# Expert heads of a transformer stack: half a shared unit ahead of the last stage's ranks, its down products behind the loop, and the second transpose amid the first up products

**Trace summary.** How to read it: one execution, slowest core, us unless ns; L and a number is a source line. 1 busy time by engine, 2 the same in 40 slices (tenths; PEclk the granted TensorE clock), 3 DMA queues, 4 the chain that set the end, 5 groups by cost and what they waited for, 6 DMA issues and landing times.

```text
span 696.4 us, 13179 instructions
## 1 busy us (share of the span) xinstructions
PE 632.4 (91%) x5198; PEld 475.4 (68%) x5198; DVE 475.7 (68%) x983; ACT 332.6 (48%) x555; POOL 228.6 (33%) x201
## 2 busy tenths in 40 slices
PE   5999888999999999889999998879999999889992
PEld 4755455667565766679987565666667757589992
DVE  6588767768775766475655889787656556766562
ACT  3377644224666565233722677636655551423330
POOL 4000011001436363526750000114464652077751
PEclk9999998999999999999999999999999999989996
DMA  8400000006002212001349000000113020112102
GB/s 329 185 1 2 1 1 0 1 1 272 1 2 63 59 35 63 1 31 35 50 128 432 1 2 1 1 1 1 41 24 93 1 62 2 61 38 45 52 31 102
DMA packets 7645, 39.26 MB, mean 56 GB/s; under 512 B 1937, under 2 KB 2289, under 8 KB 6161
## 3 DMA queue, kind: packets, MB, share of 16 engines
q1 hardware_dynamic: 5216, 33.57, 14.0%
q0 software_dynamic: 2368, 4.85, 3.1%
HBM read 33.86 MB, written 5.08 MB: 56 GB/s over the span
## 4 chain that ended last, share of the span: by engine, by line
PE 67%; DVE 16%; issue 5%; ACT 4%; POOL 4%; DMA 2%; DVEq 0%; SPq 0%; POOLq 0%; ACTq 0%
PE banks L1993 6%; PE banks L948 5%; PE banks L936 5%; PE banks L513 4%; PE banks L197 4%; PE banks L455 4%; PE banks L198 3%; PE banks L199 3%; PE banks L985 3%; PE banks L2004 3%; DVE work L740 2%; PE banks L1754 2%; PE banks L1428 2%; PE banks L1745 2%; POOL work L1129 2%
## 5 line engine op out<-in xcount | busy, mean ns | idle before, releaser
L1129 POOL TENSOR_TENSOR work<-work 128x512 f32<-128x512 f32 x64 | 86.0, 1354 | 115.6 <-ACT work L1093 115.6
L740 DVE TENSOR_REDUCE work<-banks 128x2 f32<-128x512 f32 x128 | 84.5, 688 | 24.2 <-PE banks L455 17.8
L286 POOL TENSOR_TENSOR ln_rstd<-ln_var_eps,minus_half_and_newton 128x4 f32<-128x4 f32 x16 | 17.2, 1076 | 174.2 <-DVE ln_var_eps L252 165.5
L948 PE MATMUL banks<-work 128*64 128x256 f32 x512 | 64.1, 388 | 4.0 <-ACT work L1093 3.5
L936 PEld LDWEIGHTS banks<-work_split 64*128 64x128 f32 x768 | 47.7, 186 | 12.6 <-issue 8.7
L948 PEld LDWEIGHTS banks<-work 128*64 128x64 f32 x512 | 32.8, 136 | 32.5 <-ACT work L1093 16.4
L936 PE MATMUL banks<-work_split 64*128 64x256 f32 x768 | 54.2, 287 | 0.2
L1187 DVE TENSOR_TENSOR work_split<-banks,work_split 128x512 fp32r<-128x512 f32 x32 | 22.0, 686 | 44.1 <-ACT work_split L1073 43.9
L1093 ACT ACTIVATE work<-work,small_operands 128x1024 f32<-128x1024 f32 x32 | 36.8, 1150 | 28.6 <-DVE work L1199 28.1
L1199 DVE SCALAR_TENSOR_TENSOR work<-banks,score_floor,raw_b 128x1024 f32<-128x1024 f32 x32 | 39.6, 1278 | 11.5 <-PE banks L936 11.5
L1093 ACT ACTIVATE work<-work 128x1024 f32<-128x1024 f32 x32 | 33.9, 1058 | 26.4 <-DVE work L1203 25.6
(11 more groups left out here) (335 smaller groups left out, 1509.8 us busy)
## 6 DMA issues: line engine op xcount, KB each, us to landing
raw_b<-in_wf SPq DMA_DIRECT2D x1, 6528.0 KB, 23.9
raw_a<-in_wf SPq DMA_DIRECT2D x1, 4632.0 KB, 13.5
raw_b<-reciprocal_rows SPq DMA_DIRECT2D x6, 512.0 KB, 6.0
raw_a<-reciprocal_rows SPq DMA_DIRECT2D x6, 512.0 KB, 6.5
raw_a<-in_wf SPq DMA_DIRECT2D x1, 2048.0 KB, 13.2
raw_b<-in_wb SPq DMA_DIRECT2D x1, 2048.0 KB, 17.4
raw_a<-in_wb SPq DMA_DIRECT2D x1, 2048.0 KB, 8.1
raw_b<-in_sel SPq DMA_DIRECT2D x2, 512.0 KB, 6.6
```

Source lines behind the costliest of these rows:

```text
L740: nc.vector.tensor_reduce(a_nm[:, t:t + 2, j], bank(7 - n % 2).rearrange("p (e k) -> p e k", e=2), AX.X, ALU.max, negate=True).then_inc(A[ ...
L948: last = nc.tensor.matmul(ps[DH * h:DH * (h + 1), 4, (b % 2) * S:(b % 2 + 1) * S], w_v[:, 2 * b + kb, (2 * p + h) * DH:(2 * p + h + 1) * D ...
L1129: nc.gpsimd.tensor_tensor(w_ps[g % 2].rearrange("p (h q) -> p h q", h=2), v[:, :, 0, :], v[:, :, 1, :], ALU.add).then_inc(W["ps"].sem, 1)
```

**Starting point.**

| what | us or share |
|---|---|
| time, median of 3 | 702.35 |
| profiled execution, its own time and its span | 698.18 and 696.4 |
| PE, DVE, ACT, POOL busy | 91%, 68%, 48%, 33% |
| granted TensorE clock from 611 to 616, and from 617 on, in `f3` | 0.50, and 1.00 |
| granted TensorE clock from 310 to 312 in `f1` | 0.50 |
| `f3`: index product ends, first transpose, last down product ends | 609.87, 617.76, 682.9 |
| `f1`: index product ends, first transpose, last down product ends | 315.67, 322.31, 354.9 |

**Task.**

```python
# layer 1: every token goes to the one best of 8 experts
expert = jnp.argmax(feats @ centroids.T, axis=1)
alpha  = jax.nn.sigmoid(jnp.sum(feats * centroids[expert], -1, keepdims=True))
h  = (xs - mu) * rsqrt(var + EPS) * g + b              # per expert
ys = xs + relu(h @ W1e.T + b1e) @ W2e.T + b2e
out = alpha * y + (1.0 - alpha) * feats
# layer 3: the two best of 8 experts, and a shared unit for all tokens
topk_w, topk_i = jax.lax.top_k(softmax(xt @ gate_w.T), 2)
y = sum over the two of topk_w * ((silu(xt @ gate_k[e]) * (xt @ up_k[e])) @ down_k[e])
shared = silu(xt @ sh_gate) * (xt @ sh_up) @ sh_down
return y + shared
# around every part: x = x + tanh(gate) * part(layernorm(x))
```

**Patch.** In `f3` only the gate half of the first shared unit, then six unread products, stand ahead of the ranks; the other half and the three further units follow the ranks; twelve unread products follow the index product, where the down products stood. The down products run after the loop, and their sums are added to the residual there, from banks 2 and 3. All four up products are copied to memory by ScalarE, and VectorE multiplies the third and fourth shared units inside the loop. ScalarE runs one small Silu at the start of the stage and one behind its Exp. In both stages the second tile's transpose moves to the middle or the end of the first tile's up products. In `f1` the unread products become 5, 12 and 15 (from 3, 15 and 30), and the sum over the normed tokens goes ahead of the address loads and of the first weights. Ahead of both stages five more unread products stand in the norm.

```diff
@@ norm_pe
-                    stream(6)
+                    stream(11 if h == 0 and n in (3, 7) else 6)
@@ f1_pe
-            waste_pe(3)
+            waste_pe(5)
             ranks_pe(pe, 0)
+            waste_pe(12)
+            index_pe(pe, 0)
             waste_pe(15)
-            index_pe(pe, 0)
-            waste_pe(30)
...
                 last.then_inc(G["up"], 1)
+                if j == 0:
+                    across(1)
...
             across(0)
-            across(1)
             up(0)
@@ f1_dve
             tiles_dve(dve, order, 0, W_F1)
+            for h in range(2):
+                r, v = [a[:, 4 * h:4 * h + 4, :].rearrange("p t d -> p (t d)") for a in (res, xn)]
+                order.done(nc.vector.scalar_tensor_tensor(out=r, in0=v, scalar=gate[:, 3:4], in1=r, op0=ALU.mult, op1=ALU.add))
             at = tile_addresses(0, W_F1)
+            order.wait()
...
             weights(1)
-            tokens_in(dve, order, 3, xn)
@@ f3_pe
-            shared(0)
-            shared(1)
+            shared(0, (0,))
+            waste_pe(6)
             ranks_pe(pe, 1)
-            shared(2)
-            shared(3)
+            shared(0, (1,))
+            for u in range(1, 4):
+                shared(u)
             index_pe(pe, 1)
-            for h in range(2):
+            waste_pe(12)
+
+            def shared_down(h):
                 pe.wait_ge(s_sh[h], 2)
                 for t in range(4):
                     for f in range(2):
-                        last = nc.tensor.matmul(ps[:, 6 + h, t * P:(t + 1) * P], k_sh[f][:, (4 * h + t) * P:(4 * h + t + 1) * P],
+                        last = nc.tensor.matmul(ps[:, 2 + h, t * P:(t + 1) * P], k_sh[f][:, (4 * h + t) * P:(4 * h + t + 1) * P],
...
                     last.then_inc(K[("gate", "up")[k]], 1)
+                    if j == 0 and k == 0:
+                        across(1)
...
+            pe.wait_ge(s_return, 2)
             across(0)
-            across(1)
+            pe.wait_ge(s_ss, 4)
             up(0)
...
                 down(j)
+            for h in range(2):
+                shared_down(h)
@@ f3_act
+            nc.scalar.activation(inner, inner, ACT.Silu)
             for u in range(4):
                 act.wait_ge(s_su, u + 1)
-                if u < 2:
-                    nc.scalar.activation(k_up[u], bank(2 * u + 1), ACT.Copy)
+                nc.scalar.activation(k_up[u], bank(2 * (u % 2) + 1), ACT.Copy)
                 nc.scalar.activation(k_ss[u], bank(2 * (u % 2)), ACT.Silu).then_inc(s_ss, 1)
             act.wait_ge(s_lx, 2)
             nc.scalar.activation(wide_e, wide_e, ACT.Exp).then_inc(s_le, 1)
+            nc.scalar.activation(inner, inner, ACT.Silu)
@@ f3_dve
-            for u in range(4):
+            for u in range(2):
                 shared_hidden(dve, u)
...
-            for h in range(2):
-                dve.wait_ge(s_sd, h + 1)
-                r = res[:, 4 * h:4 * h + 4, :].rearrange("p t d -> p (t d)")
-                nc.vector.scalar_tensor_tensor(out=r, in0=bank(6 + h), scalar=gate[:, 7:8], in1=r,
-                                               op0=ALU.mult, op1=ALU.add).then_inc(s_sr, 1)
             for j in range(n):
...
                     weights(j + 2)
+                if 2 <= j < 4:
+                    shared_hidden(dve, j)
+            for h in range(2):
+                dve.wait_ge(s_sd, h + 1)
+                r = res[:, 4 * h:4 * h + 4, :].rearrange("p t d -> p (t d)")
+                order.step(nc.vector.scalar_tensor_tensor(out=r, in0=bank(2 + h), scalar=gate[:, 7:8], in1=r,
+                                                          op0=ALU.mult, op1=ALU.add))
```

More of the change, by code:

```diff
@@ L1933, in build @@
         K = {n: sem("f3_" + n) for n in ("w", "across", "xt", "gate", "up", "silu", "hidden", "down", "y")}
-        s_su, s_ss, s_sd, s_sr = [sem("shared_" + n) for n in ("gate_up", "silu", "down", "added")]
+        s_su, s_ss, s_sd = [sem("shared_" + n) for n in ("gate_up", "silu", "down")]
         s_sh = [sem(f"shared_hidden_{h}") for h in range(2)]
@@ L1943, in build @@
         k_sh = [raw_a[:, K_SH + T * k:K_SH + T * (k + 1)] for k in range(2)]
-        k_up = [raw_a[:, K_SH + 2 * T + 512 * k:K_SH + 2 * T + 512 * (k + 1)] for k in range(2)]
+        k_up = [raw_a[:, K_SH + 2 * T + 512 * k:K_SH + 2 * T + 512 * (k + 1)] for k in (0, 1, 6, 7)]
         k_ss = [raw_a[:, K_SH + 2 * T + 512 * k:K_SH + 2 * T + 512 * (k + 1)] for k in range(2, 6)]
@@ L1952, in f3_pe, with shared @@
             logits_pe(xf, col("gate_w"), 5, ready=2 * m + 1)
-            def shared(u):
+            def shared(u, parts=(0, 1)):
                 h, f = UNITS_SH[u]
@@ L1957, in shared @@
                     pe.wait_ge(s_ss, u - 1)
-                for k in range(2):
+                for k in parts:
                     last = nc.tensor.matmul(bank(2 * (u % 2) + k), sh_w[:, (2 * k + f) * P:(2 * k + f + 1) * P], half(xf, h),
                                             start=True, stop=True)
-                last.then_inc(s_su, 1)
+                if 1 in parts:
+                    last.then_inc(s_su, 1)
             pe.wait_ge(ld["f3"], 16)
-            shared(0)
-            shared(1)
+            shared(0, (0,))
+            waste_pe(6)
             ranks_pe(pe, 1)
-            shared(2)
-            shared(3)
+            shared(0, (1,))
+            for u in range(1, 4):
+                shared(u)
             index_pe(pe, 1)
-            for h in range(2):
+            waste_pe(12)
+            def shared_down(h):
                 pe.wait_ge(s_sh[h], 2)
@@ L1979, in across @@
                 got_wait(pe, 1, j)
-                if j == 1:
-                    pe.wait_ge(s_sr, 1)
                 if j >= 2:
@@ L1995, in up @@
                     last.then_inc(K[("gate", "up")[k]], 1)
+                    if j == 0 and k == 0:
+                        across(1)
             def down(j):
                 pe.wait_ge(K["hidden"], j + 1)
-                if j == 1:
-                    pe.wait_ge(s_sr, 2)
                 if j >= 2:
@@ L2053, in shared_hidden @@
             dve.wait_ge(s_ss, u + 1)
-            nc.vector.tensor_tensor(half(k_sh[f], h), k_ss[u], k_up[u] if u < 2 else bank(2 * (u % 2) + 1), ALU.mult)\
+            nc.vector.tensor_tensor(half(k_sh[f], h), k_ss[u], k_up[u], ALU.mult)\
                 .then_inc(s_sh[h], 1)
```

**Effect.** Run time went down by 0.7%.

The changed kernel takes 694.93 us, the median of 20 runs (691.75 to 699.03), against 701.73 us for the kernel before in 20 runs beside it (695.47 to 706.70). The ratio is 0.993 with a 95% interval of 0.991 to 0.9951, which is 4.9 us less (3.4 to 6.3). The two medians alone lie 6.8 us apart and the means of the same runs (700.67 and 695.33) 5.3 us; the text goes by the ratio. The profiled execution took 691.75 us and spans 690.0 us, 6.4 less than the one before.

A forecast was written before the change was run, and what follows sets the result against it. The prediction took TensorE to set the last expert stage's end and GpSimd's fetches and returns to limit the first. Gains of 2.3 + 0.9 + 0.2 = 3.4 us gave 699.0 us, between 697.3 and 700.9 us.

The forecast's parts named there:

- the down products cost nothing behind the loop: Last expert stage: 32 shared down products, about 3.6 us at full clock, hide in VectorE's 7.74 us wait for returned rows.
- the clock would fall ahead of the loop, at a price of 1.3 to 3 us: Last stage: TensorE idles until the first fetch lands, the clock probably falls, taking 1.3 to 3 us off the gain.
- the last stage's sum: Last expert stage: loop start about 4.3 us sooner, less 1.3 to 3 us for the clock, leaves about 2.3 us.
- the first fetch release the loop: Last stage: first fetch, issued at 610.9, lands 2.5 to 3.1 us later; up products start near 614.2, about 4.3 us sooner.
- the 0.2 us ahead of the ranks: Last expert stage: a little saved ahead of the last ranks, 0.2 us on top of the other gains.
- 2.5 us (2.3 and 0.2): Last expert stage: 2.3 us left from the earlier loop start, and 0.2 us ahead of the last ranks.
- GpSimd's returns hold back the first stage, 0.9 us: First expert stage: loop starts some 3.5 us sooner, but GpSimd's unbroken fetches and returns limit the stage's gain to 0.9 us.
- the clock did fall once more, as the prediction feared: Strongest way to the other side: low clock for two last-stage tiles and again in the first stage, 703.2 us; slower: 0.06.
- The time, 699.0 us with a range from 697.3 us: Whole kernel: 699.0 us, between 697.3 and 700.9 us; chances 0.82 faster, 0.12 within 0.2%, 0.06 slower.
- 3.4 us in all: Whole kernel: last stage 2.3 us, first stage 0.9 us and ahead of the last ranks 0.2 us.

**Why the prediction was wrong in its time, and right in the last stage's gain by luck.**

The main cause of the shorter time, as far as the traces show it, is the start of the last expert stage's loop. With the change the third tile's up products come 10.67 us behind the index product (10.68 and 10.95 us in two more traces) instead of 13.55 us. The 32 down products of the shared unit had stood there for 6.15 us, most of them at the lower clock, 0.50 of full speed; moved behind the loop they take 3.74 us, hidden under the return of the rows, and twelve unread products in their place keep the clock at 1.00.

**That the down products cost nothing behind the loop:** right. VectorE waits another 2.15 us for the returned rows after their sums. But the move alone brought little: with only the down products moved the loop's start shrank from 13.55 to 12.53 us, because TensorE stood idle and the first tile's up products took 3.49 us at 0.50 of the clock, where the next tile's took 1.78 us.

**That the clock would fall ahead of the loop, at a price of 1.3 to 3 us:** wrong, and this is the step of the last stage's sum that failed. The prediction let the twelve unread products end 1.3 us behind the index product, as if each were one instruction of 0.11 us, and let TensorE idle from there until the first fetch landed, 2.2 to 2.8 us. But each product is two instructions: the twelve took 2.92 us, and TensorE was idle for 1.11 us. The granted clock stayed at 1.00 from there to the end of the loop, so the price was nothing. Without those products, and all else as changed, TensorE was idle for 4.00 us, the clock fell to 0.50 for almost 7 us, and the loop's start took 12.40 us. So the products carry 1.7 of the 2.9 us, and the move about 1.0 us. An idle stretch of the length that the prediction had in mind was not measured. The Trainium skill, page "TensorE: Matmul & The Clock Gate", Part 1 under "What's actually happening", says that the clock is gated by how busy the engine has lately been and has only two levels; the 0.50 and 1.00 of these traces agree, while one fall came with no gap in TensorE's work just before it (last section).

**What the prediction put at nothing:** the third fetch. It let the first fetch release the loop 4.3 us behind the index product, and the first tile's up products did start 4.63 us behind it, 4.0 us sooner than before. But GpSimd issues the first three fetches at 607.35, 608.76 and 610.34, and the third lands 3.43 us after its start, at 613.77. The first tile's up products were done at 613.04, so TensorE waited 0.78 us, and of the 4.0 us 2.9 us were left at the third tile. Nor did the 0.2 us ahead of the ranks come: the index product ended 13.8 us behind the logits, 13.5 us before. The clock was at 0.50 there from 595.0 to 598.4; in two traces with the same order of work and the clock at 1.00 it ended 13.4 us behind them. Both eat part of what the clock gave, so that the last stage gained 2.5 us, where the prediction had 2.5 us (2.3 and 0.2) for other reasons. That this number came out is luck: two errors cancel. The Trainium skill, page "Perfetto Trace Analysis", section "DMA Instruction — SWDGE (GPSIMD)", says that the profile ends such an instruction when its descriptors are written and not when the data has moved; here the row shows 1.27 us, and the landing comes at 3.43 us.

**That GpSimd's returns hold back the first stage, 0.9 us:** right. Its loop began 2.9 us sooner when that stage alone was changed, but the rows came home late enough that VectorE waited 1.39 us for them, and the stage gained 1.1 us there and 0.7 us in the changed kernel. There the clock did fall once more, as the prediction feared: it was at 0.50 from 318.5 to 321.9, during the first tiles, but that didn't pay the gain back. In time this part alone can't be told from nothing (ratio 0.9994, interval 0.9961 to 1.0026).

**The time, 699.0 us with a range from 697.3 us:** wrong, by 4.1 us, and from two other terms, by estimate about half each. The first is the time it started from, 702.35 us, the median of three runs (702.05 to 702.85 us): 35 and 23 further runs of the same kernel had medians of 700.13 and 700.79 us, so it was 1.6 to 2.2 us too high. The profiled execution of the same kernel, 698.18 us, stood in the same table, and 20 runs reached from 695.47 to 706.70 us, so a range that began 1.7 us below the forecast was too narrow as well. The second is all that lies outside the two stages, which the prediction put at nothing: it had 3.4 us in all, the two stages gave 3.2 us in the trace, and the two timings say 4.9 and 5.4 us. What that rest of 1.7 to 2.2 us is, or whether it is noise, stays open. The spread between runs goes with the granted clock: in the 35 runs of the kernel before, those with the lower mean clock took longer, from 695.93 us at 0.974 to 706.27 us at 0.958, and the first stage's logits, ahead of which the kernels differ by at most five unread products, began anywhere from 302.6 to 309.3 us in eight traces.

**What stays open:** whether the gain is larger than what the two stages explain, 3.2 to 3.7 us. The two timings of the changed kernel say 4.9 us (3.4 to 6.3) and 5.4 us (3.0 to 7.7), so both reach down to it. Over all its runs the changed kernel had a mean clock of 0.976 against 0.968 before, but that is no sign of a gain elsewhere. In the two profiled executions the clock was low for 38.8 us before and 26.7 us after. Of this difference some 7 us lie ahead of the last loop and some 5 us at the very end, where no product is left (684.9 to 696.4 before, 683.7 to 690.0 after); in all the rest it was low for 20.5 us in both. One place that may add to the gain was seen: when the clock fell ahead of the ranks in a kernel with the old order there, the shared products took 5.23 us instead of 3.54 us and the index product, with four unread products more on its way, ended 15.2 us behind the logits instead of 13.5 us. In the changed kernel the clock fell at the same place, and the index product ended 13.8 us behind them. How often that happens was not measured, so it is argued and not shown.

**What to carry to other kernels.**

When work is moved out of the way of a matmul loop, look at what TensorE then does until the loop's first data lands: here the move alone brought 1.0 us at the loop's start, and unread products of 2.92 us in the idle time brought 1.7 us more by holding the clock. Take the length of such filler from a row that shows how many instructions one product is; the prediction had it at less than half. Follow the chain past the first landing to the second and third, since the loop starts at full pace only when their rows are there. And before a range is set, take the spread from more than three runs, and compare stages between fixed marks in two traces rather than their start times.

**What the runs showed of the hardware.**

The granted clock did not change at once with the engine's work. Without the twelve products TensorE was idle from 616.06 on and the clock still 1.00 up to 619, and once at 0.50 it stayed there until about 626 though TensorE was busy without a gap from 622. It also fell, at about 616.7, in the middle of unread products, in the kernel before with twelve of them around its index product: TensorE had had no gap since 613.78, and what ran before were the index product's matmuls of 24 columns. Executions of the same code differ with the clock: the stretch between the two expert stages took 236.5 to 237.7 us in four traces, with a mean granted clock of 0.99, and 240.5 to 241.2 us in four others, with 0.96 or 0.97, and the changed kernel was in both groups. The Trainium skill, page "TensorE: Matmul & The Clock Gate", Part 1, says that the number of slow products differs between runs of one kernel, which agrees with these.
